# Moving the small steps of a GELU mixture-of-experts stage to other places in the order of its hidden units

**Profile.** One profiled execution on the slowest core, in us unless ns is written; L12 is line 12 of the kernel. 1 busy time (PEld: TensorE's weight loads), 2 busy tenths in 40 slices (PEclk: granted clock), 3 DMA queues, 4 the chain that ended last, 5 costly groups with the idle time before them and its releaser, 6 DMA issues. The chain is left out here.

```text
span 2977.0 us, 44702 instructions
## 1 busy us (share of the span) xinstructions
PE 2570.6 (86%) x12888; PEld 1658.9 (56%) x12888; DVE 2070.6 (70%) x4112; ACT 1462.4 (49%) x2742; POOL 773.9 (26%) x734
## 2 busy tenths in 40 slices
PE   6999988699999997799996999977777777699997
PEld 5888854244444443688885676643222222366665
DVE  5666668677777773466654767748888899767775
ACT  3333323266666665223323666645555555366664
POOL 1011010023333333100101122106566666512110
PEclk9999989599999998799997999988989999899999
DMA  4211225322322230221120111100000000011102
GB/s 155 68 56 54 65 89 189 80 70 70 72 73 72 72 73 24 87 68 60 50 68 28 46 46 57 57 11 1 1 0 0 0 0 1 0 57 58 56 30 85
DMA packets 128300, 160.07 MB, mean 54 GB/s; under 512 B 20672, under 2 KB 83072, under 8 KB 127824
## 3 DMA queue, kind: packets, MB, share of 16 engines
q1 hardware_dynamic: 128176, 158.60, 18.1%
HBM read 131.91 MB, written 26.25 MB: 53 GB/s over the span
## 5 line engine op out<-in xcount | busy, mean ns | idle before, releaser
L1676 DVE TENSOR_REDUCE a_max_of<-a_a 128x1 f32<-128x512 f32 (+3 forms) x608 | 382.9, 660 | 138.1 <-PE a_a L1756 80.8
L1604 ACT ACTIVATE a_probs<-a_b 128x512 f32<-128x512 f32 (+3 forms) x768 | 334.8, 498 | 147.2 <-PE a_b L1768 115.2
L759 DVE SCALAR_TENSOR_TENSOR a_hid<-a_u,a_gelu_b,a_gate_bc 128x512 f32<-128x512 f32 x320 | 236.5, 746 | 176.7 <-ACT a_u L934 154.3
L2115 POOL TENSOR_TENSOR a_hc<-a_h,a_c_bc 128x512 f32<-128x512 f32 x256 | 324.9, 1273 | 99.2 <-DVE a_h L2032 93.4
L374 ACT ACTIVATE a_silu<-a_x 128x512 f32<-128x512 f32 x160 | 95.6, 597 | 458.7 <-PE a_x L464 458.7
L934 ACT ACTIVATE a_u<-a_u,w_f_b 128x512 f32<-128x512 f32 x336 | 218.5, 656 | 189.3 <-PE a_u L1034 187.7
L2276 PE MATMUL a_y<-a_hc,w_ident 128*128 128x512 f32 x512 | 292.0, 675 | 11.4 <-POOL a_hc L2115 10.7
L233 DVE TENSOR_TENSOR a_prod<-a_silu,a_x 128x512 f32<-128x512 f32 x160 | 110.0, 687 | 234.1 <-PE a_x L470 232.6
L1752 PE MATMUL a_a<-a_k_stack,a_q_stack 96*128 96x512 bf16 (+3 forms) x768 | 237.2, 348 | 38.4 <-DVE a_k_stack L1723 23.5
L1768 PE MATMUL a_b<-a_q_stack,a_k_stack 99*128 99x512 bf16 (+3 forms) x768 | 199.5, 334 | 12.3 <-ACT a_probs L1604 7.3
L2176 ACT ACTIVATE a_c_bc<-a_c 128x512 f32<-128x512 f32 x128 | 76.3, 596 | 244.2 <-POOL a_hc L2115 173.0
(11 more groups left out here) (246 smaller groups left out, 6125.7 us busy)
## 6 DMA issues: line engine op xcount, KB each, us to landing
a_gate_bc<-gate_rows SPq DMA_DIRECT2D x288, 256.0 KB, 4.4
qk_parts<-a1i_parts SPq DMA_DIRECT2D x96, 128.0 KB
v_rows<-a1i_v_pad SPq DMA_DIRECT2D x8, 1024.0 KB, 5.6
a_v_group<-v_rows SPq DMA_DIRECT2D x16, 512.0 KB, 4.5
a_inv_wide<-den_rows SPq DMA_DIRECT2D x64, 128.0 KB, 2.6
a_q_stack<-qk_parts SPq DMA_DIRECT2D x32, 192.0 KB, 3.1
a_k_stack<-qk_parts SPq DMA_DIRECT2D x96, 64.0 KB, 3.0
a_k_stack<-qk_parts SPq DMA_DIRECT2D x32, 192.0 KB, 3.2
```

Of the source, the lines that this page charges most:

```text
L759: dve.scalar_tensor_tensor(out=out, in0=act_out, scalar=gelu_b1[:, u:u + 1], in1=gate_bc[:, e, :], op0=ALU.subtract, op1=ALU.mult).then_in ...
L1604: act.activation(probs[:, j % 2, h, lo:hi], b_ps[:, n % 3, lo % HALF:(hi - 1) % HALF + 1], ACT.Exp, scale=float(T) ** -0.5).then_inc(s_exp, 1)
L1676: dve.tensor_reduce(max_of[:, lo // HALF, heads[0]:heads[-1] + 1, i], a_ps[:, n % 2, 0:len(heads) * (hi - lo)].rearrange("p (h k) -> p h k ...
L2115: pool.tensor_tensor(hc[:, s % 4, :], h[:, s % 4, :], c_bc[:, (s // 2) % 2, :], ALU.mult).then_inc(s_hc, 1)
```

**Timings so far.**

| | before |
|---|---|
| time, median of 3 runs | 2972.79 us (2969.82 to 2977.51) |
| the profiled execution, its own time | 2978.72 us |
| its span in the trace | 2977.0 us |
| TensorE busy, whole span | 2570.6 us (86%) |
| VectorE busy | 2070.6 us (70%) |
| ScalarE busy | 1462.4 us (49%) |
| first and last start of `up` (L1034) in the two GELU stages, between which the scan stage lies | 1627.7 and 2950.0 us |
| TensorE busy in 1800 to 1850 us, inside the first | 47.45 of 50 us, at full granted clock |
| VectorE, ScalarE and GpSimd busy there | 38.14, 31.72 and 14.30 us |

**Computes.**

```python
COST_LAMBDA, TOP_K = 1e-07, 2
HID = [128, 256, 384, 512, 128, 256, 384, 512]
def _forward(x, ..., expert_params):
    E = len(expert_params)
    h = x @ down_w + down_b
    cost = jnp.array([w1.shape[0] * w1.shape[1] + w2.shape[0] * w2.shape[1] for w1, _, w2, _ in expert_params], jnp.float32)
    logits = x @ router_w + router_b - COST_LAMBDA * cost
    probs = jax.nn.softmax(logits, axis=-1)
    topv, topi = jax.lax.top_k(probs, TOP_K)
    gate = jax.nn.softmax(topv, axis=-1)
    out = jnp.zeros_like(h)
    for k in range(TOP_K):
        mask = jax.nn.one_hot(topi[..., k], E, dtype=h.dtype)
        acc = jnp.zeros_like(h)
        for e, (w1, b1, w2, b2) in enumerate(expert_params):
            hm = h * mask[..., e:e + 1]
            acc = acc + (_gelu(_gelu(hm) @ w1 + b1) @ w2 + b2)
        out = out + acc * gate[..., k:k + 1]
    out = out + 0.1 * (_gelu(_gelu(h) @ shared_w1 + shared_b1) @ shared_w2 + shared_b2)
    out = out @ up_w + up_b
    out = out + (_gelu(x) @ core_w + core_b)
    return out

# in the chain of stages, fourth and sixth of six:
x = x + 0.5 * _L1_ffn_ref(_layernorm(x, axis=-1), ...)
```

**Modification.** Each step keeps its instructions and its waits; only the unit behind which it is issued differs. On TensorE `finish` of the last chunk goes from unit 5 to 7, `h_out` from 9 to 8 and `turn_gates` from 15 to 17. On ScalarE `exps` goes from 9 to 8, `tanhs` from 12 to 11 and `keep_gates` from 15 to 17; `h_in` goes from 10 to 9. On VectorE `choose` goes from 7 to 6, `pick` from 10 to 8, `hits` from 11 to 9, `low_h` from 12 to 11, and `add` from 9 to 12; `weigh` stays at 13.

```diff
@@ -791,16 +791,16 @@
                     if not first:
                         if u == 4:
                             mix(c - 1, 1 - par)
-                        if u == 9:
+                        if u == 12:
                             add(c - 1)
                     if not last:
-                        if u == 7:
+                        if u == 6:
                             choose(c + 1)
-                        if u == 10:
+                        if u == 8:
                             pick(c + 1)
+                        if u == 9:
+                            hits(c + 1)
                         if u == 11:
-                            hits(c + 1)
-                        if u == 12:
                             low_h(c + 1, 1 - par)
                         if u == 13:
                             weigh(c + 1)
@@ -944,13 +944,13 @@
                             keep_half(c + 1, 1)
                         if u == 7:
                             core_in(c + 1, 1 - par)
+                        if u == 8:
+                            exps(c + 1)
                         if u == 9:
-                            exps(c + 1)
-                        if u == 10:
                             h_in(c + 1, 1 - par)
-                        if u == 12:
+                        if u == 11:
                             tanhs(c + 1)
-                        if u == 15:
+                        if u == 17:
                             keep_gates(c + 1)
                 if not last:
                     unit(c + 1, 0)
@@ -1068,7 +1068,7 @@
                         down(c, par, u - LAG)
                     elif not first:
                         down(c - 1, 1 - par, UNITS + u - LAG)
-                    if u == 5 and not first:
+                    if u == 7 and not first:
                         finish(c - 1, 1 - par)
                     if not last:
                         if u == 3:
```

**Estimate beforehand.** TensorE was taken to bound the GELU stages, with at most 53 us of waits to win. Gains of 22, 14 and 8 us made 44, less 7 for the gates' way: net 37, so 2936 us, 8 times in 10 within 2916 to 2962.

**Effect.** The edit saved 0.98% of the run time.

The changed kernel takes 2945.08 us, the median of four runs (2942.40 to 2946.24). The kernel before took 2972.36 us, the median of the four runs beside it. The ratio is 0.9902, with a 95% interval of 0.9890 to 0.9914. The medians are 27 us apart, and the ratio, which is estimated from all the runs, makes it 29 us (26 to 33 us): the change makes the kernel about 1.0% faster. The forecast was 2936 us.

What follows compares the result with a forecast made beforehand.

Steps and rivals of the forecast that it cites:

- what sets the pace: In the GELU stages TensorE is busy nearly always and loses time only waiting for VectorE, 53 us at most.
- The gates, 22 us: With the gates turned at unit 17 instead of 15, TensorE's wait for them goes: 14 x 1.6 = 22 us.
- Finish, 14 us: With `finish` at unit 7, `mixed` is ready and TensorE's wait for it goes: 14 x 1.0 = 14 us.
- The waits for `hid`, 8 us for half of them: TensorE's waits at units 11 and 12 come from VectorE's backlog; half of their 17 us goes, 8 us.
- The way of the gates, a charge of 7 us: The first spread load, issued two units later, may land late for the first unit: 0.5 us a chunk, 7 us lost.

Runs made afterwards that it cites:

- all but the gates: The changed kernel with the gates turned and kept at unit 15 again: 2949.85 us, ratio 0.9922 to the kernel before.
- choice alone: The kernel before with only the choice of experts, the hidden input and the add at their new units: 2965.03 us, ratio 0.9970.

**Why the prediction was right in its direction and too large in one term.**

**The direction, and what sets the pace: right.** The forecast was that TensorE sets the pace in the two GELU stages, that only its waits for VectorE can be won, and that the kernel would be 37 us faster, 2936 us. It took 2945.08 us, 27 us (medians) to 29 us (ratio 0.9902) less than before. The main cause is that TensorE stands less behind VectorE's backlog: a chunk of the same work takes 41.49 instead of 43.85 us, and TensorE stands idle for 0.4 instead of 2.5 us of it. Its weight loads had four waits, 1.22 us for `mixed`, 0.99 and 0.76 us for `hid` (the gated hidden units) and 2.01 us for the gates. They now have two for `hid`, 0.49 and 0.80 us, and one of 0.64 us ahead of `h_out`, each with some 0.24 us that aren't a wait.

**The gates, 22 us: this step failed.** The forecast was that the wait for the gates goes, seven times in each stage, and nothing takes its place. With the gates moved alone, the kernel gained 4 us (ratio 0.9986), and a chunk 0.31 us; added to the rest of the change the move brings 6 to 8 us, 0.60 us a chunk. While TensorE stood for the gates, VectorE was also making the hidden units that come next. With the stop taken away, TensorE runs into those units: in one stage 11.6 us of waits ahead of the gates went, 6.5 us of waits for `hid` came, and 1.9 us for `mixed`. The gates' wait was where the backlog was met, not what it cost.

**Finish, 14 us: right.** With `finish` moved alone the kernel gained 15 us (ratio 0.9950), and in the trace the two stages got 12.5 us shorter. Its wait went, and no other took its place. VectorE makes `mixed` behind unit 4. In the kernel before it was ready at 1766.07 us, and `finish`, behind unit 5, stood for it and began at 1766.12 us. Behind unit 7 it waits for nothing.

**The waits for `hid`, 8 us for half of them: right in size, by luck.** With the choice of experts, the hidden input and the add moved alone the kernel gained 9 us (ratio 0.9970). But not half of the waits went. In that kernel both went, 1.27 us a chunk without the 0.24 of each, and `h_out`, issued one unit earlier, waited 0.97 us (0.73 us without the 0.24) for `core` instead, which the forecast didn't have. In the whole change this wait is 0.64 us, and the waits for `hid` stand two units later, at units 16 and 17.

**The way of the gates, a charge of 7 us: not there.** The first spread load was forecast to land 3.1 to 5.0 us after its issue, with the first unit wanting it after 3.6 us. The first load landed after 3.2 us (3.1 us in the kernel before), and the unit began 3.67 us after the issue and had not waited. The median, 5.0 us, is that of eight loads behind one another, and the first of them is the quick one. The forecast also spoke of over a microsecond of slack on VectorE there; what the trace of the kernel before shows ahead of that unit is 0.64 us of idle time.

**The sum.** By the lengths of the two GELU stages in the traces, less the 1.9 us of each slow chunk (they are told of in the last section), the terms are 12.5 us for `finish`, 12 us for the choice, the hidden input and the add, and 4 to 8 us for the gates (moved alone, and on top of the rest). These give 29 to 33 us, and the stages of the changed kernel are 33 us shorter. So the forecast of 37 us came near in part by luck: the gates were put 14 to 18 us too high, and the 7 us charged for their way weren't there. The measured times give 27 to 29 us, with part of the difference in stretches that no edit touches. The stretch between the two GELU stages, which no edit touches, took 648.4 us in the profile of the changed kernel against 641.2 us before; in the other traces it took 641.2 (the added instruction behind unit 11), 640.9 (all but the gates), 643.8 (finish alone), 644.0 (choice alone), 646.4 (gates alone) and 647.6 us (the instruction behind unit 7). It varies by more than the change's smaller parts, and whether it tends to be longer in the changed kernel was not settled. The kernel with the instruction behind unit 7 has GELU stages as short as the changed kernel's, and was 38 us faster than the kernel before beside it (2940.84 against 2978.38 us). So 33 us of shorter stages went with 27 us in one comparison and with 38 us in another.

**What shows the cause.** One more VectorE instruction of 0.68 us, put behind unit 11 of the changed kernel, made each chunk 0.59 us longer. The same instruction behind unit 7, where VectorE stands idle, left the stages at 321.8 and 321.9 us, against 321.8 and 321.4 us without it. If ScalarE alone had been the limit, with its two table loads of 1.28 us each, neither would have cost anything. These loads do hold up ScalarE: in the changed kernel unit 8 of GELU ends at 1767.16 us and unit 9 begins at 1770.01 us. In the kernel before, VectorE stood 1.63 us for ScalarE behind them, just ahead of its crowded stretch. How much of the backlog comes from that no run shows. "ScalarE: Activation LUTs" of the Trainium skill, in "What ACT_TABLE_LOAD costs", gives about 1283 ns for the load and 1380 ns for a drain with it. The trace agrees with the first (1.28 us) and shows no second: the 2.85 us between the two units are two loads, the exponentials (0.23 us) and some 0.06 us. The measurement decides here.

**What to carry to other kernels.**

A wait for one product of an engine that has fallen behind isn't worth its length. Ask what that engine does next, and when the waiting engine will need that: if its instructions stand without a gap, as VectorE's did here from unit 11 to 17, moving the consumer back moves most of the wait (here it gained 4 us of the 22 us forecast). What helped here was to take work out of that stretch, into one in which the engine stands idle. Moving the large step of the other engine (here `finish`) nearer to the stretch may help too: with that move alone the first wait for `hid` fell from 0.99 to 0.53 us. And when eight loads are issued in a row, the first one's landing is read by itself, not as the median.

**What the hardware showed that was not expected.**

In the second GELU stage of the kernel before, two chunks took 45.75 instead of 43.86 us. The difference is seen in the timeline, VectorE and GpSimd alone, first at the same place of a chunk that took 43.86 us, and then in one that took 45.76 us:

```profile
1802.19 2.45 POOL L881 TENSOR_TENSOR a_xn<-a_xn,a_rstd 128x1024 f32<-128x1024 f32 x1
1802.21 0.68 DVE L767 TENSOR_TENSOR a_hid_lo<-a_hid,a_hid_hi 128x512 fp32r<-128x512 f32 x1
...
1803.51 1.68 DVE L767 TENSOR_TENSOR a_hid_lo<-a_hid,a_hid_hi 128x512 fp32r<-128x512 f32 x1
```

```profile
2781.69 1.89 POOL L881 TENSOR_TENSOR a_xn<-a_xn,a_rstd 128x1024 f32<-128x1024 f32 x1
2781.71 2.42 DVE L767 TENSOR_TENSOR a_hid_lo<-a_hid,a_hid_hi 128x512 fp32r<-128x512 f32 x1
...
2783.54 2.84 POOL L882 TENSOR_TENSOR x<-x,a_end_bias 128x1024 f32 x1
...
2784.72 2.22 DVE L767 TENSOR_TENSOR a_hid_lo<-a_hid,a_hid_hi 128x512 fp32r<-128x512 f32 x1
```

VectorE's subtraction of two tensors takes 0.68 us by itself. While GpSimd is at work it ends about 0.55 us after GpSimd's instruction has ended: 2784.13 against 2783.58 us, 2786.94 against 2786.38 us, and in the quick chunk 1805.19 against 1804.64 us. So it waits out the other's instruction and then does its own. In both chunks the records of the two start 0.02 us apart, GpSimd's first. In the quick chunk VectorE's instruction took its 0.68 us and GpSimd's 2.45 us; in the slow one GpSimd's took 1.89 us and VectorE's 2.42 us. Once VectorE went first, once it did not. In the slow chunk TensorE then stood 1.04 us for `hid_lo` and 1.27 us ahead of the next turning of the input, where the quick chunk has no wait of over 0.3 us. That is the 1.9 us. "SBUF — State Buffer" of the Trainium skill, in "Who interferes with whom", says that a VectorE `tensor_tensor` with both inputs in SBUF contends with GpSimd's reads, that the ports they share are an exclusive lock, and that the order of issue decides who blocks. The trace agrees that one of the two is held until the other is done; the recorded starts, GpSimd's first both times, don't tell which is held. The same stretch made three chunks of the kernel with only the choice moved take 45.0 us, and none of the changed kernel's. No run settles whether the change protects from it.
